# Three places of a two-layer gated cross-attention kernel: the first stage by halves, one shared unit between turns and logits, the first queries stored by themselves

### What is the reference?

```python
def layer_0(x, ctx):                      # x 8x100x256, ctx 8x361x256, float32
    h = layernorm(x)
    Q, K, V = h @ Wq.T + bq, ctx @ Wk.T + bk, ctx @ Wv.T + bv
    a = softmax(where(mask, -1e9, Q @ K.T / sqrt(256)))
    x = x + tanh(g_xattn[0]) * (a @ V)
    h = layernorm(x)
    logits = h @ w_router.T               # 16 experts, the best one of each token
    shared = silu(h @ w_gate.T) * (h @ w_up.T) @ w_down.T
    x = x + tanh(g_ffn[0]) * (shared + experts(h, logits))
    return x
def layer_1(x, ctx):
    h = layernorm(x)                      # 16 heads of 16
    q, k, v = h @ wq.T, ctx @ wk.T, ctx @ wv.T
    x = x + tanh(g_xattn[1]) * ((softmax(q @ k.T / 4) @ v) @ wo.T + bo)
    ...                                   # self-attention, shared and routed experts
```

### Which lines change?

Stage a: the rows of x, their statistics, roots and normalised rows go in two halves. TensorE multiplies a tile of ones 30 times before its first weights; the weights Wq and Wk, the biases and the gates are issued by ScalarE, and SyncE waits for the first half of x, the identity and both weights before it issues the mask, the bias row, the contexts (in four groups of two batches) and the rest. The fold is copied by ScalarE; each unit of queries stands between the transposes, the first half of tokens first. Stage b: unit 0 of the shared part stands half ahead of and half behind the last transposes, unit 1's first half behind the last logits; the first two transposes of sorted rows stand ahead of and behind the last unit, and the experts begin on another pair of banks. Stage c: batch 0's queries are stored and loaded before those of batches 1 to 3 are stored, and the split of the queries is read out one piece later.

```diff
-GU_BANKS = [(0, 1), (2, 3), (6, 7)]
-GROUPS = [(0, 2), (2, 4), (4, NB)]
+GU_BANKS = [(2, 3), (0, 1), (6, 7)]
+GROUPS = [(0, 2), (2, 4), (4, 6), (6, NB)]
+WARM = 30
+BETWEEN = 1
...
 @block.sync
             for a, z in by16(T):
-                sp.dma_start(x[a:z], A["x"][a:z]).then_inc(s("ld_x"), 16)
...
+                sp.dma_start(x[a:z, 0:NB // 2], A["x"][a:z, 0:NB // 2]).then_inc(s("ld_x"), 16)
+            sp.dma_start(ident, A["consts"][:, cs["ident"]]).then_inc(s("ld_x"), 16)
+            for a, z in by16(T):
+                sp.dma_start(x[a:z, NB // 2:], A["x"][a:z, NB // 2:]).then_inc(s("ld_const"), 16)
...
+            sp.wait_ge(s("filled"), FILL["pads"])
+            sp.wait_ge(s("ld_x"), 48)
+            sp.wait_ge(s("ld_w0"), 32)
             (mask, bias row)
+            load_context(0)
+            load_context(1)
+            (Wv, rest of the constants; then groups 2 and 3)
...
+            store_first_q(0, 1)
             sp.wait_ge(s("filled"), FILL["queries"])
             sp.wait_ge(s("c_qst0"), 64)
             load_q(0)
+            store_first_q(1, NB // 2)
+            load_k(1, 0)
             load_k(1, 1)
+            sp.wait_ge(s("c_qst0"), 128)
             load_q(1)
...
 ScalarE
+            nc.scalar.dma_start(bqk[:], A["bqk"]).then_inc(s("ld_gates"), 16)
+            (both gates)
+            for w, n in ((wq0, "L0_xattn_Wq"), (wk0, "L0_xattn_Wk")):
+                nc.scalar.dma_start(w[:], ...).then_inc(s("ld_w0"), 16)
...
+                if u == 2 * FT - 2:
+                    xg_copy(0)
+            xg_copy(1)
...
 TensorE, stage a
-            pe.wait_ge(s("ld_w0"), 64)
-            pe.wait_ge(s("ld_const"), 64)
+            for _ in range(WARM):
+                mm(PB[7][:, 0:128], ones[:, 0:128], ones[:, 0:128], True, True)
+            pe.wait_ge(s("ld_w0"), 32)
             (fold)
+            ln_pe("a", range(0, 2))
             (bias products)
+            queries(0)
+            ln_pe("a", range(2, 3))
+            queries(1)
+            ln_pe("a", range(3, 4))
+            constants(0)
+            queries(2)
+            constants(1)
+            queries(3)
...
 TensorE, stage b
+            ln_pe_b(range(3))
+            pe.wait_ge(s("ld_wb"), 112)
+            logits(range(6))
             shared_gu(0, (0,))
+            ln_pe_b(range(3, 4))
+            shared_gu(0, (1,))
+            logits(range(6, NB))
+            shared_gu(1, (0,))
...
+            for u in range(3, 2 * FT - 1):
+                shared_gu(u)
+            pe.wait_ge(s("b_sil"), 2 * FT - 2)
             slots_T(0)
+            shared_gu(2 * FT - 1)
+            slots_T(1)
...
 TensorE and ScalarE, stage c
+                    if half and EARLY[n] == BEFORE[half][BETWEEN]:
+                        c_queries(half - 1)
```

More of the change, by code:

```diff
@@ L69, in shared_bank @@
     return (b + NB // 2) % 8
-GU_BANKS = [(0, 1), (2, 3), (6, 7)]
-GROUPS = [(0, 2), (2, 4), (4, NB)]
+GU_BANKS = [(2, 3), (0, 1), (6, 7)]
+GROUPS = [(0, 2), (2, 4), (4, 6), (6, NB)]
+BESIDE = [0, 16 * 2, 0, 0]
 ST = [2, 3, 5]
@@ L367, in build @@
         names = [f"ld_ctx{g}" for g in range(len(GROUPS))]
-        names += ["ld_x", "ld_const", "ld_small", "ld_w0", "ld_mask", "ld_wb", "ld_wc",
-                 "dve_step", "act_step", "stats", "filled", "stored"]
+        names += ["ld_x", "ld_const", "ld_gates", "ld_w0", "ld_mask", "ld_wb", "ld_wc",
+                 "dve_step", "stats", "filled", "stored"]
         names += ["n_var", "n_std", "n_hN", "n_tp", "n_hT"]
         turn = "abcdef".index
-        LN_PARTS = dict(a=[(0, NB)], b=[(0, NB - 2), (NB - 2, NB)], c=[(0, NB // 2), (NB // 2, NB)], d=UNITS,
+        LN_PARTS = dict(a=[(0, NB // 2), (NB // 2, NB)], b=[(0, NB - 2), (NB - 2, NB)], c=[(0, NB // 2), (NB // 2, NB)], d=UNITS,
                         e=[(0, NB // 2), (NB // 2, NB - 2), (NB - 2, NB)], f=FPARTS)
@@ L423, in load_context @@
                             .then_inc(s(f"ld_ctx{g}"), 16)
-            for i, n in enumerate(("g_xattn", "g_ffn")):
-                sp.dma_start(gates[:, 2 * i:2 * i + 2], A[n].partition_broadcast(128)).then_inc(s("ld_const"), 16)
-            sp.dma_start(brow["bv"][:], A["L0_xattn_bv"].partition_broadcast(128)).then_inc(s("ld_const"), 16)
+            sp.wait_ge(s("filled"), FILL["pads"])
+            sp.wait_ge(s("ld_x"), 48)
+            sp.wait_ge(s("ld_w0"), 32)
             for a, z in by16(T):
                 sp.dma_start(mask8[a:z], A["mask"][a:z]).then_inc(s("ld_mask"), 16)
-            sp.wait_ge(s("filled"), FILL["pads"])
-            for g in range(len(GROUPS)):
+            sp.dma_start(brow["bv"][:], A["L0_xattn_bv"].partition_broadcast(128)).then_inc(s("ld_mask"), 16)
+            load_context(0)
+            load_context(1)
+            sp.dma_start(wv0[:], A["L0_xattn_WvT"].rearrange("(k p) n -> p k n", p=128)).then_inc(s("ld_ctx1"), 16)
+            sp.dma_start(consts[:, 128:], A["consts"][:, 128:]).then_inc(s("ld_ctx1"), 16)
+            for g in range(2, len(GROUPS)):
                 load_context(g)
             for n, w in (("bo", "L1_xattn_bo"), ("n1", "L1_ffn_norm1_w"), ("n2", "L1_ffn_norm2_w")):
-                sp.dma_start(brow[n][:], A[w].partition_broadcast(128)).then_inc(s("ld_small"), 16)
+                sp.dma_start(brow[n][:], A[w].partition_broadcast(128)).then_inc(s("ld_wb"), 16)
             sp.dma_start(wr[:], A["L0_ffn_w_routerT"].rearrange("(k p) n -> p k n", p=128)).then_inc(s("ld_wb"), 16)
@@ L533, in _, with store_first_q @@
                 load_k(0, part)
[L535 to L541, removed]
+            def store_first_q(a, z):
+                for ready, hl in (("c_qh", 0), ("c_ql", 1)):
+                    for odd in range(2):
+                        sp.wait_ge(s(ready), odd + 1)
+                        sp.dma_start(qx_dram[a:z, odd, hl].rearrange("b p t -> p b t"),
+                                     qx[0][:, hl, odd, T * a:T * z].rearrange("p (b t) -> p b t", t=T).bitcast(f32)) \
+                            .then_inc(s("c_qst0"), 16)
+            store_first_q(0, 1)
             sp.wait_ge(s("filled"), FILL["queries"])
@@ L625, in _ @@
             inverse_root("a")
-            pool.wait_ge(s("ld_mask"), 32)
+            pool.wait_ge(s("ld_mask"), 48)
             for b in range(NB):
@@ L779, in ln_act, with query_copy, constant_copy @@
                         .then_inc(s("n_hT"), 1)
-            act.wait_ge(s("filled"), FILL["ones"])
[L782 to L787, removed]
+            nc.scalar.dma_start(bqk[:], A["bqk"]).then_inc(s("ld_gates"), 16)
+            for i, n in enumerate(("g_xattn", "g_ffn")):
+                nc.scalar.dma_start(gates[:, 2 * i:2 * i + 2], A[n].partition_broadcast(128)).then_inc(s("ld_gates"), 16)
+            for w, n in ((wq0, "L0_xattn_Wq"), (wk0, "L0_xattn_Wk")):
+                nc.scalar.dma_start(w[:], A[n].rearrange("(k p) n -> p k n", p=128)).then_inc(s("ld_w0"), 16)
+            act.wait_ge(s("filled"), FILL["ones"])
+            act.wait_ge(s("ld_gates"), 48)
+            nc.scalar.activation(tg[:], gates[:], ACT.Tanh).then_inc(s("a_csb"), 1)
+            act.wait_ge(s("a_fold"), 1)
+            nc.scalar.activation(fold[:], bank3(2, KT, D), ACT.Copy, scale=1.0 / 16).then_inc(s("a_foldsb"), 1)
+            ln_act("a", range(0, 2))
+            def query_copy(u):
+                half, n = u // KT, u % KT
                 act.wait_ge(s("a_t"), u + 1)
-                if u == 0:
-                    act.wait_ge(s("a_foldsb"), 1)
                 nc.scalar.activation(tT[:, n, HALF * half:HALF * (half + 1)], PB[4 + u % 2][:, 0:HALF], ACT.Identity,
                                      bias=foldv[:, n:n + 1]).then_inc(s("a_tsb"), 1)
-            for half in range(2):
+            def constant_copy(half):
                 act.wait_ge(s("a_c"), half + 1)
@@ L796, in _ @@
                                      bias=fold0[:]).then_inc(s("a_csb"), 1)
+            act.wait_ge(s("a_ccsb"), 1)
+            query_copy(0)
+            ln_act("a", range(2, 3))
+            query_copy(1)
+            ln_act("a", range(3, 4))
+            constant_copy(0)
+            query_copy(2)
+            constant_copy(1)
+            query_copy(3)
             act.wait_ge(s("filled"), FILL["pads"])
@@ L826, in _, with xg_copy @@
             nc.scalar.activation(r1[:, 1, :], r1[:, 0, :], ACT.Sigmoid).then_inc(s("b_sig"), 1)
+            def xg_copy(i):
+                act.wait_ge(s("b_xt"), i + 1)
+                if i >= 2:
+                    act.wait_ge(s("b_gu"), i - 1)
+                nc.scalar.activation(xgT[:, i % 2], bank3(6, KT, 128), ACT.Copy).then_inc(s("b_xtsb"), 1)
             for u in range(2 * FT):
@@ L847, in _ @@
                         act.wait_ge(s("b_au"), i - 1)
-                    nc.scalar.activation(sil[:, i % 2, :], PB[2 * (i % 2)][:, :], ACT.Silu).then_inc(s("b_esil"), 1)
-                if i + 1 < NPAIR:
-                    xg_copy(i + 1)
```

(91 more changed lines are left out.)

10 lines of the change are left out of this document (removed).

### What does the profiler show before the change?

One profiled execution on the slowest core, in us unless ns is written; L12 is line 12 of the kernel. 1 busy time (PEld: TensorE's weight loads), 2 busy tenths in 40 slices (PEclk: granted clock), 3 DMA queues, 4 the chain that ended last, 5 costly groups with the idle time before them and its releaser, 6 DMA issues.

```text
span 547.8 us, 9338 instructions
## 1 busy us (share of the span) xinstructions
PE 501.7 (92%) x3392; PEld 335.1 (61%) x3392; DVE 277.2 (51%) x664; ACT 187.5 (34%) x443; POOL 160.8 (29%) x179
## 2 busy tenths in 40 slices
PE   1989889899999979999999989999999999999992
PEld 1736656445546657887787767777876665444441
DVE  3436563212123838565567796888763316223452
ACT  1234331211112344555555555456663104100000
POOL 3012015101113505422233363525301376200242
PEclk9999988999999998999999999999999999999997
DMA  8999941349977896878555305800000053102100
GB/s 233 289 285 340 349 174 44 94 164 375 385 278 243 238 193 203 222 182 229 147 161 137 86 2 198 265 1 3 1 1 1 24 160 99 55 19 69 28 11 24
DMA packets 52154, 82.33 MB, mean 150 GB/s; under 512 B 10704, under 2 KB 40792, under 8 KB 52007
## 3 DMA queue, kind: packets, MB, share of 16 engines
q1 hardware_dynamic: 46331, 69.58, 42.9%
q0 software_dynamic: 5776, 12.13, 7.0%
HBM read 66.87 MB, written 15.15 MB: 150 GB/s over the span
## 4 chain that ended last, share of the span: by engine, by line
PE 76%; DVE 11%; DMA 4%; issue 3%; ACT 2%; SPq 1%; POOL 1%; POOLq 0%; DVEq 0%; ACTq 0%
PE pb L1514 70%; DVE hN L1078 2%; DMA qx_dram<-big_r 1%; DVE nmx L1375 1%; DMA row_bv<-in_L_xattn_bv 1%; DVE prob L1378 1%; PE pb L1925 1%; DVE bn L1065 1%; POOL rstd L621 1%; PE pb L1785 1%; DVE ctxbuf L1305 1%; PE pb L1524 1%; PE pb L1695 1%; DVE nmx L1283 1%; DMA hN<-yt_dram 1%
## 5 line engine op out<-in xcount | busy, mean ns | idle before, releaser
L1514 PE MATMUL pb<-split 128*100 128x362 f32 (+2 forms) x320 | 77.4, 326 | 5.2 <-DVE nmx L1283 2.7
L1514 PE MATMUL pb<-ring,big 128*116 (+1 forms) x232 | 76.8, 578 | 1.1 <-ACT big L837 1.1
L1283 DVE TENSOR_REDUCE nmx<-pb 100x1 f32<-100x361 f32 x128 | 62.8, 527 | 22.4 <-PE pb L1514 21.9
L1514 PEld LDWEIGHTS pb<-split 128*100 128x100 f32 (+2 forms) x320 | 55.3, 180 | 15.0 <-DVE nmx L1283 5.3
L1514 PEld LDWEIGHTS pb<-ring,big 128*116 128x116 f32 (+1 forms) x232 | 31.2, 162 | 43.2 <-issue 40.6
L954 ACT ACTIVATE big<-pb 121x400 f32<-121x400 f32 (+1 forms) x96 | 48.1, 504 | 21.6 <-PE pb L1514 18.9
L706 POOL TENSOR_TENSOR shift<-consts,nmx 100x400 fp32r<-100x400 f32 x32 | 28.2, 882 | 76.0 <-DVE nmx L1283 75.9
L1514 PE MATMUL pb<-big,arena 121*32 121x100 f32 (+3 forms) x1072 | 47.4, 261 | 1.7 <-ACT arena L804 1.2
L1514 PEld LDWEIGHTS pb<-big,arena 121*32 121x32 f32 (+3 forms) x1072 | 28.7, 112 | 18.2 <-issue 6.9
L1514 PE MATMUL pb<-hT,wgu 128*128 128x400 f32 (+1 forms) x100 | 35.5, 501 | 0.3 <-DVE hN L1361 0.3
L1514 PE MATMUL pb<-shift 100*121 100x400 f32 (+1 forms) x96 | 34.8, 362 | 0.0
(11 more groups left out here) (274 smaller groups left out, 845.4 us busy)
## 6 DMA issues: line engine op xcount, KB each, us to landing
ring<-in_L_ffn_gate_up_proj SPq DMA_DIRECT2D x12, 1024.0 KB, 10.5
split<-kx_dram SPq DMA_DIRECT2D x64, 181.0 KB, 4.0
ring<-in_L_ffn_down_proj SPq DMA_DIRECT2D x12, 512.0 KB, 7.9
kx_dram<-split POOLq DMA_DIRECT2D x16, 362.0 KB, 4.1
ctxbuf<-in_L_ffn_gate_up_proj SPq DMA_DIRECT2D x4, 1024.0 KB, 9.5
ring<-in_L_ffn_W_experts SPq DMA_DIRECT2D x4, 1024.0 KB, 12.6
split<-qx_dram SPq DMA_DIRECT2D x64, 50.0 KB, 2.2
ctxbuf<-in_ctxT SPq DMA_DIRECT2D x6, 361.0 KB
```

Source lines behind the costliest of these rows:

```text
L1283: nc.vector.tensor_reduce(nmx[:, t % 4, q:q + 1], PB[SB[n % 3]][0:T, 0:CTX], AX.X, ALU.max, negate=True) \
L1514: return nc.tensor.matmul(o, l, r, start=start, stop=stop)
```

### How long did it take before?

| | before |
|---|---|
| time, median of 3 | 551.49 us |
| the profiled execution: its time, its span | 549.56 us, 547.8 us |
| mean granted TensorE clock | 0.982 |
| PE busy (share of the span) | 501.7 us (92%) |
| DVE, ACT, POOL busy | 277.2, 187.5, 160.8 us |
| granted clock 76 to 80, 80 to 84, 84 to 88, 88 to 92 us | 0.66, 0.50, 0.56, 1.00 |
| granted clock 202 to 206, 206 to 210, 210 to 214 us | 1.00, 0.63, 0.95 |
| idle of PE until the load of the first queries landed | 2.46 us |
| SyncE issued the four loads of the sorted rows from | 99.15 us |
| the stores of the first queries were issued from, DVE free of them | 190.19, 191.80 us |

### What happened to the run time?

Change in run time: -2.5%.

The changed kernel took 538.43 us, the median of three executions (536.65 to 540.01), against 551.49 us before: a ratio of 0.9753, 95% interval 0.971 to 0.9796. The profiled execution took 536.65 us with a span of 534.7 us; PE is busy 500.6 us (94% of the span), at a mean granted clock of 0.987.

What follows compares the result with a forecast made beforehand. The prediction took TensorE to bound the kernel, busy 92% of the span: its start, clock and few gaps. Stage a minus 7, stage b minus 2.5 to 3 and minus 1, stage c minus 3.5: sum minus 14, 537.5 us, range 531.5 to 543.5.

Steps and rivals of the forecast that it cites:

- First stage: Stage a, up to the first scores: half-speed matmuls become full speed, first scores near 27 us instead of 34.09; minus 7.
- Shared units and transposes: Stage b: filled gaps and removed waits, minus 2.5 to 3; shorter stretch at half clock, minus 1.
- the low clock: Stage b, from 78.81 us: about 10 us at half clock, which the fuller approach may shorten a little; minus 1.
- as the prediction feared: Stage b: no more gain counted, since loads of the sorted rows only go out at 99 us and TensorE would wait.
- First batch's queries alone: Stage c: one batch lands some 4 us earlier, removing 2.46 us of TensorE idle time and part of the low clock; minus 3.5.
- The way to the other side: Stage a: slow products until 14 us, late contexts, ending 5 us later; other places give back 3; 553.5 us; slower 0.04.

### Why the total came out as predicted, and one of its three terms did not

The kernel went from 551.49 to 538.43 us, where 537.5 (531.5 to 543.5) was predicted. The main cause is the first stage: its first scores start 9.52 us earlier, at 24.57 instead of 34.09 us, more than seven tenths of the 13.1 us by which the span fell. It is made of full speed from the first weights on and of work laid side by side in halves.

- **What bounds the kernel.** Predicted: TensorE, its start, its clock and its gaps. So it was. Its busy time fell from 501.7 to 500.6 us, but the 500.6 hold 9.0 us of products of ones that compute nothing; without them it fell by 10.1 us, and the span by 13.1.
- **First stage, predicted minus 7, measured minus 9.5.** The mechanism was right and mis-sized in both parts. All 7 us were put down to half speed that the products of ones would take away; the order by halves was given nothing of its own. With these products alone, added to the kernel before, the first scores came 5.0 us earlier; taken out of the changed kernel, 3.4 us later than in its first trace and 1.7 us later than in the slowest of the five traces that have the same first stage. The remaining 4.5 to 6 us are of the early weights (the fold starts at 10.11 instead of 11.26 us) and of the order: even with the products added, the old order needs 18.26 us from the fold to the scores, the new one 14.46, since the old one has 2.1 us of gaps and its clock falls to 0.67 between 16 and 21 us. The new order is not safe from that fall: in one of five traces it came too, and the new order then needed 16.21 us. The weights landed near 10.1 us, not near 9.5. Early weights and halves were not tried apart from each other.
- **Where the old start lost its speed.** The prediction read half speed from durations (0.47 us for 256 columns) while the granted clock said 1.00 in those rows, and that held: with the products ahead, the fold's 3.75 us became 1.89, at the same granted clock of 1.00. The Trainium skill, "TensorE: Matmul & The Clock Gate", "What's actually happening", has 1.2 GHz as the default of an idle engine and 2.4 GHz as the rate of a busy one; by that rule, the trace agrees.
- **Shared units and transposes, predicted minus 3.5 to 4, measured minus 6.1** (5.22 up to the first expert pair, 0.88 within the pairs). Filled gaps and the removed wait were seen; the low clock was allowed 1 us only. With the units behind the last logits again, the granted clock was 0.50 from 70 to 78 us and the first pair started 3.55 us later in its stretch. That is the larger part, but it is not there in every execution: in a repeated trace of the unedited changed kernel the clock fell all the same (0.50 from 70 to 74 us), and the stretch up to the first pair took 35.17 us, about as long as with the units behind (35.41). The early transposes gave 1.1 us, 0.9 of it within the pairs, since ahead of them they run into a wait of 1.36 us for the sorted rows, as the prediction feared. With the units behind the logits, where no such wait arose, the stretch up to the first pair is still 1.7 us shorter than before the change (35.41 against 37.08), so the two parts don't add up.
- **First batch's queries alone: predicted minus 3.5, measured plus 2.6. This step failed.** "One batch should land some 4 us earlier, which removes TensorE's 2.46 us of idle time" was right by itself: the load of batch 0's queries started at 180.79, 4.3 us after its store's first issue, where it had started 9.5 us after (199.70 less 190.19), and the wait fell from 2.46 us, for the load, to 0.89 us, for ScalarE. The prediction did not follow the queue further; what happens behind batch 0's scores is the term that it put at nothing. The stores of batches 1 to 3 now stand between, and the queries of batch 1 are issued behind them. The queue of SyncE in the changed kernel:

```profile
180.79 3.56 SPq L538 DMA_DIRECT2D split<-qx_dram  x8
184.39 2.09 SPq L548 DMA_DIRECT2D qx_dram<-big_r  x4
186.53 3.76 SPq L527 DMA_DIRECT2D split<-kx_dram  x8
190.99 3.91 SPq L538 DMA_DIRECT2D split<-qx_dram  x8
```

  and in the kernel before:

```profile
199.70 3.54 SPq L528 DMA_DIRECT2D split<-qx_dram  x8
203.29 1.82 SPq L517 DMA_DIRECT2D split<-kx_dram  x4
205.15 4.04 SPq L528 DMA_DIRECT2D split<-qx_dram  x8
```

  Batch 1's queries go out 2.4 us after batch 0's scores begin (190.99 less 188.56), where it was 0.2 us (205.15 less 204.92). TensorE reaches batch 1's scores at 196.87 us and stands until 199.51, and then the clock is at 0.54 and 0.60 for 4 us. With the queries stored together again, the wait at batch 1 was gone, and the kernel took 535.19 us, a ratio of 0.9742 (0.9693 to 0.979). That ratio alone does not set it apart from the changed kernel's 0.9753; the place of the loss is seen in the traces, cut at batch 0's scores:

| from the last pair | to batch 0's scores | from there to the first output projection | wait at batch 1 |
|---|---|---|---|
| old order, 3 traces | 32.49 to 32.75 us | 30.35 to 31.77 us | none |
| new order, first trace | 31.82 us | 33.76 us | 2.65 us |
| new order, 4 further traces | 29.12 to 29.63 us | 35.48 to 36.81 us | 3.08 to 5.29 us |

  So the forecast gain did come ahead of batch 0's scores, some 3 us in four traces of five (in the first trace eight records of query products took 4.45 instead of 2.85 us, at a granted clock of 0.59 from 173 to 177 us, and left 0.7 us of it). Behind them the new order lost more. Over both parts the three traces of the old order have 63.0, 63.1 and 64.3 us, the five of the new one 64.6 to 66.4, so the size of the loss is less sure than its sign. How much of the gain ahead is the earlier load and how much the split of the queries, which is read out later, was not tried apart.

  Batch 1's scores waited for its queries, not for its keys:

```profile
L527 SPq DMA_DIRECT2D split<-kx_dram x8: 419/421/512, 186.5 to 189.9; - x8
DMA to landing us min/median/max: 4.1/5.2/6.9
...
L538 SPq DMA_DIRECT2D split<-qx_dram x8: 302/420/788, 191.0 to 194.5; - x8
DMA to landing us min/median/max: 4.3/4.8/5.3
```

  The keys, issued until 189.9 us, had landed by about 197 us at the latest. The queries, the last of them issued at 194.5 us, landed about 5 us later, and TensorE went on at 199.51. In the repeated execution it was the same: the keys had landed by about 202 us, the last queries were issued at 199.3 us and took 4.9 to 5.7 us, and TensorE went on at 205.03. In the kernel before the same eight loads took a median of 2.8 us to land. There the DMA engines were busy for a share of 0.70 (205 to 211 us), here for 0.97 (191 to 199 us), so the queries were issued later and landed more slowly too.
- **The way to the other side.** The prediction's way to a slower kernel had the products of ones at half speed until 14 us, and the contexts, held back until the weights land, late. The products ended at 10.3 us, at 10.9 in the slowest trace. The loads behind the weights were in time in the first trace; in the repeated execution of the same kernel they were not: 0.94 us of waiting at batch 2, for the rest of the constants that are loaded beside the contexts, then half speed, 2.5 us in all. It was real, but not of a size to turn the result.

So the sum met the time by luck: two terms that were too small, by some 2.5 us each, stood against one of the wrong sign, 6 us off. Nor is 13.1 us a fixed size. The same kernel, run again later, took 544.73 us beside 550.92 for the kernel before, 6.2 us less. Its profiled execution had a mean granted clock of 0.974, against 0.987 in the first trace. Three of its stretches were longer: from the first scores to the end of the first cross-attention by 2.5 us, from there to the first expert pair by 3.3 us, and from the first output projection of the second cross-attention to the end by 4.0 us.

### What carries over to other kernels?

When a transfer is split so that its first part lands early, follow the queue to the next consumer as well: the parts put behind it must still be in time, or the wait only moves one batch on. Read TensorE's clock from the durations of like products as well as from the granted clock, and price a gap with the slow work that comes behind it: here 1.3 us of gaps around the last transposes cost 3.6 us together with the fall of the clock behind them, in the traces where filling them kept the clock up. And compare kernels by stretches between the same pieces of work when the difference is below what executions of one kernel spread over.

### What did the runs show of the hardware?

- At the start TensorE ran at half speed with a granted clock of 1.00 in the profile. The thirty products of ones took 9.04 us for 60 records in one execution, 8.31, 8.62, 9.12, 9.70 and 9.70 us in five others: the speed rises at a different moment each time. In the shortest of these a record took 421 ns on average until 3 us and 275 ns from 5 us on, in one of the two longest 421 ns until 6 us and 275 ns from 8 us on. Two traces took 9.70 us, and there the products themselves held the fold back from 10.1 to 10.77 us. The Trainium skill, "TensorE: Matmul & The Clock Gate", "What's actually happening", says that the number of slow products at the start is "run-variable"; these runs agree.
- The granted clock of one and the same kernel differed between executions. In stage b with the units between the turns it stayed at 1.00 in four traces and fell to 0.50 in a fifth; with the units behind, it fell in all three. So this filling makes the fall rare and doesn't rule it out.
- A wait of 2.65 us for loaded data was followed by 4 us at a clock of 0.54 to 0.60; behind the waits of 3.08 to 5.29 us in the four other traces the clock fell as well, to between 0.50 and 0.59. The Trainium skill, same page, "HAM oscillation — how this bites in real kernels", describes such a fall behind waits for data, in a kernel whose waits were of about 3 to 5 us; in kind the traces agree, and here it came behind 2.65 us too.
- The four stores of four batches' queries (200 KB each) took a median of 6.2 to 6.8 us to land in three traces. Those of three batches' (150 KB) took 3.3 to 3.6 us in five, and those of one batch's (50 KB) 1.8 us in one trace but 3.2 to 3.5 us in the other four: here a third of the bytes did not land sooner, except once.
